# First attention with fp16 parts in the projections, and a new order of the next head's preparation

**Trace summary.** How to read it: one execution, slowest core, us unless ns; L and a number is a source line. 1 busy time by engine, 2 the same in 40 slices (tenths; PEclk the granted TensorE clock), 3 DMA queues, 4 the chain that set the end, 5 groups by cost and what they waited for, 6 DMA issues and landing times. The chain is left out here.

```text
span 2657.1 us, 51743 instructions
## 1 busy us (share of the span) xinstructions
PE 2472.9 (93%) x19976; PEld 1553.2 (58%) x19976; DVE 1901.5 (72%) x3690; ACT 1481.2 (56%) x2662; POOL 1000.0 (38%) x987
## 2 busy tenths in 40 slices
PE   6899999999999999999996999779999997999999
PEld 5577777777777777777763444452232224566665
DVE  5778867778677786777867666547899974855544
ACT  3466666666666666666774443323567775543332
POOL 1255545555455554555564666500011003410000
PEclk7899999999999999999998999875999998999999
DMA  3000000000000000000004446330000001522121
GB/s 111 1 11 7 11 8 1 11 7 11 7 2 11 8 11 7 7 6 7 11 2 159 131 126 130 71 111 1 1 25 25 1 2 43 161 86 65 60 72 49
DMA packets 51834, 105.05 MB, mean 40 GB/s; under 512 B 9288, under 2 KB 13512, under 8 KB 51592
## 3 DMA queue, kind: packets, MB, share of 16 engines
q1 hardware_dynamic: 50376, 100.96, 12.8%
q0 software_dynamic: 1216, 0.79, 0.1%
HBM read 94.84 MB, written 6.68 MB: 38 GB/s over the span
## 5 line engine op out<-in xcount | busy, mean ns | idle before, releaser
L542 POOL TENSOR_TENSOR a_p_lo<-a_p,a_p_hi 128x512 f16<-128x512 f32 (+3 forms) x640 | 650.5, 1022 | 629.9 <-ACT a_p_hi L696 626.5
L771 DVE TENSOR_TENSOR a_s<-a_ps_s,a_neg_rows 128x512 f32<-128x512 f32 (+3 forms) x640 | 386.9, 605 | 129.8 <-PE a_ps_s L616 80.5
L695 ACT ACTIVATE a_p<-a_s 128x512 f32<-128x512 f32 (+3 forms) x640 | 360.3, 563 | 210.9 <-DVE a_s L771 209.8
L629 PE MATMUL a_ps_z<-a_v_hi,a_p_hi 128*128 128x129 f16 x2176 | 398.6, 221 | 3.4 <-DVE a_zn L781 3.4
L631 PE MATMUL a_ps_z<-a_v_hi,a_p_lo 128*128 128x129 f16 x2176 | 397.3, 220 | 0.0
L630 PE MATMUL a_ps_z<-a_v_lo,a_p_hi 128*128 128x128 f16 x2176 | 396.7, 219 | 0.0
L1851 DVE TENSOR_REDUCE a_partial<-a_ps_m 128x1 f32<-128x512 f32 (+3 forms) x640 | 346.3, 603 | 43.1 <-PE a_ps_m L1775 20.6
L745 DVE TENSOR_REDUCE a_partial<-a_ps_aux 128x1 f32<-128x512 f32 (+3 forms) x640 | 361.1, 601 | 0.0
L1832 ACT ACTIVATE a_p<-a_ps_s 128x1024 f32<-128x1024 f32 (+3 forms) x320 | 268.0, 896 | 164.8 <-PE a_ps_s L1802 164.3
L696 ACT ACTIVATE a_p_hi<-a_s 128x512 f16<-128x512 f32 (+3 forms) x640 | 354.3, 554 | 0.0
L629 PEld LDWEIGHTS a_ps_z<-a_v_hi,a_p_hi 128*128 128x128 f16 x2176 | 212.5, 98 | 51.0 <-issue 17.5
(11 more groups left out here) (345 smaller groups left out, 5543.0 us busy)
## 6 DMA issues: line engine op xcount, KB each, us to landing
f_cw<-cw SPq DMA_DIRECT2D x160, 256.0 KB, 4.0
w_stage<-in_f_chunks SPq DMA_DIRECT2D x25, 384.0 KB, 3.2
wa_stage_odd<-in_w_odd SPq DMA_DIRECT2D x10, 640.0 KB, 3.8
f_experts<-in_f_experts SPq DMA_DIRECT2D x8, 512.0 KB, 9.3
f_cw<-cw SPq DMA_DIRECT2D x16, 224.0 KB, 3.1
wa_stage_even<-in_w_even SPq DMA_DIRECT2D x9, 384.0 KB, 2.9
set_wmod<-in_wmod SPq DMA_DIRECT2D x2, 1536.0 KB, 9.0
f_cw<-cw SPq DMA_DIRECT2D x16, 192.0 KB, 2.8
```

Of the source, the lines that this page charges most:

```text
L542: nc.gpsimd.tensor_tensor(p_lo[:, u % PR, c:QB], p32[:, u % EB, c:QB], p_hi[:, u % PR, c:QB], ALU.subtract).then_inc(p_lo_ready, 1)
L629: nc.tensor.matmul(z[:, 0:P + 1], p_hi[:, u % PR, q], v_hi[v][:, kt, 0:P + 1], start=(kt == 0 and t % 2 == 0), stop=False)
L695: nc.scalar.activation(p32[:, u % EB, c:QB], s32[:, u % SR, c:QB], ACT.Exp, scale=scale)
L771: nc.vector.tensor_tensor(s32[:, u % SR, c:QB], ps_s[:, u % SB, c:QB], neg_rows[:, h % 2, qb * QB + c:(qb + 1) * QB], ALU.add).then_inc(s_ ...
```

**Timings so far.**

| what | value |
|---|---|
| time, median of 3 runs | 2661.25 us (2659.09 to 2665.94) |
| profiled execution, its own time | 2658.89 us |
| its span | 2657.1 us |
| mean granted TensorE clock | 0.957 |
| TensorE (PE) busy | 2472.9 us, 93% |
| VectorE (DVE) busy | 1901.5 us, 72% |
| ScalarE (ACT) busy | 1481.2 us, 56% |
| GpSimd (POOL) busy | 1000.0 us, 38% |
| head 0 prepared alone, first matmul to the combined maxima | 47.83 to 94.71 us |
| first attention, about | 47 to 1400 us |

**Reference program.**

```python
q = jnp.einsum('bsd,hed->bhse', x, W_Q)
k = jnp.einsum('bsd,hed->bhse', x, W_K)
v = jnp.einsum('bsd,hed->bhse', x, W_V)
scores = jnp.einsum('bhse,bhme->bhsm', q, k) * scale
scores = jnp.where(causal, jnp.float32(-1000000000.0), scores)
pattern = jax.nn.softmax(scores, axis=-1)
z = jnp.einsum('bhsm,bhme->bhse', pattern, v)
out = jnp.einsum('bhse,hde->bsd', z, W_O)
```

**Modification.** The leading parts and rests of the input and of the Q, K and V weights become fp16. The weights are multiplied by 64 ahead of the split, which is one more GpSimd pass over 512 or 1024 columns in every SPLIT, and the projections' results are multiplied by 1/64 as they are split: ScalarE by its scale, VectorE by a scalar_tensor_tensor in place of a tensor_tensor. The preparation of a head is put in another order: from the second block of tokens on, each QK projection is followed by a share of the maxima of the block before it, and the V projections come one for every two of the last sixteen maxima.

```diff
     def prep(h):
-        items = [("QK", h, which, b) for b in range(NB) for which in "KQ"]
-        if h % 2 == 0:
-            items += [("V", h, tp) for tp in range(NT // 2)]
-        return items + [("MAX", h, qt, kb) for qt, kb in MAXES]
+
+        maxima = [("MAX", h, qt, kb) for qt, kb in MAXES]
+        items, taken = [], 0
+        for b in range(NB):
+            for which in "KQ":
+                items.append(("QK", h, which, b))
+                if b > 0:
+                    share = TPB * b // 2
+                    items += maxima[taken:taken + share]
+                    taken += share
+        rest = maxima[taken:]
+        pairs = [("V", h, tp) for tp in range(NT // 2)] if h % 2 == 0 else []
+        for n, item in enumerate(rest):
+            if pairs and n % 2 == 0:
+                items.append(pairs.pop(0))
+            items.append(item)
+        return items
...
-        self.qk_hi = [m.sb(f"wqk_hi{i}", [P, KC, 2, P], F32R) for i in range(2)]
-        self.qk_lo = [m.sb(f"wqk_lo{i}", [P, KC, 2, P], F32R) for i in range(2)]
-        self.v_hi, self.v_lo = m.sb("wv_hi", [P, KC, 2 * P], F32R), m.sb("wv_lo", [P, KC, 2 * P], F32R)
+        self.qk_hi = [m.sb(f"wqk_hi{i}", [P, KC, 2, P], F16) for i in range(2)]
+        self.qk_lo = [m.sb(f"wqk_lo{i}", [P, KC, 2, P], F16) for i in range(2)]
+        self.v_hi, self.v_lo = m.sb("wv_hi", [P, KC, 2 * P], F16), m.sb("wv_lo", [P, KC, 2 * P], F16)
+        self.scaled = m.sb("scaled", [P, 1024])
...
                     nc.gpsimd.tensor_tensor(wo_gated[:], w[:, -D:], gate64[:], ALU.mult).then_inc(gated, 1)
+                    wide = 1024 if parity else 512
+                    nc.gpsimd.tensor_scalar(scaled[:, 0:wide], w[:, 0:wide], W_SCALE, None, ALU.mult).then_inc(w_scaled, 1)
+                    pool.wait_ge(w_scaled, n + 1)
                     pool.wait_ge(w_hi_ready[parity], (2 + parity) * (i + j + 1 - parity))
-                    nc.gpsimd.tensor_tensor(wqk_lo[parity][:].rearrange("p k c n -> p (k c n)"), w[:, 0:512],
-                                            f32(wqk_hi[parity][:]).rearrange("p k c n -> p (k c n)"), ALU.subtract)
+                    nc.gpsimd.tensor_tensor(wqk_lo[parity][:].rearrange("p k c n -> p (k c n)"), scaled[:, 0:512],
+                                            wqk_hi[parity][:].rearrange("p k c n -> p (k c n)"), ALU.subtract)
...
-                    nc.scalar.activation(out, ps_aux[:, n % AB], ACT.Copy).then_inc(aux_hi, 1)
+                    nc.scalar.activation(out, ps_aux[:, n % AB], ACT.Copy, scale=1.0 / W_SCALE).then_inc(aux_hi, 1)
...
-                    nc.vector.tensor_tensor(lo[:, h % 2, tok], ps_aux[:, n % AB], hi[:, h % 2, tok], ALU.subtract).then_inc(aux_free, 1)
+                    nc.vector.scalar_tensor_tensor(lo[:, h % 2, tok], ps_aux[:, n % AB], 1.0 / W_SCALE, hi[:, h % 2, tok],
+                                                   ALU.mult, ALU.subtract).then_inc(aux_free, 1)
...
-            h_hi = m.sb("h_hi", [P, KC, T], F32R)
-            h_lo = m.sb("h_lo", [P, KC, T], F32R)
+            h_hi = m.sb("h_hi", [P, KC, T], F16)
+            h_lo = m.sb("h_lo", [P, KC, T], F16)
```

More of the change, by code:

```diff
@@ L32, with leading @@
 LOWEST = -3e38
+W_SCALE = 64.0
 def f32(ap):
     return ap.bitcast(F32)
+def leading(ap):
+    return f32(ap) if ap.dtype == F32R else ap
 class Memory:
@@ L180, with __init__ @@
 class Beside:
-    def __init__(self, loads=(), gated=(), splits=()):
-        self.loads, self.gated, self.splits = loads, gated, splits
+    def __init__(self, loads=(), gated=(), splits=(), scales=()):
+        self.loads, self.gated, self.splits, self.scales = loads, gated, splits, scales
     def open(self, nc, m):
@@ L189, in open @@
         self.loaded, self.is_gated, self.hi_ready = m.sem("w_loaded"), m.sem("w_gated"), m.sem("w_hi_ready")
+        self.is_scaled = m.sem("w_scaled")
     def sync(self, sp):
@@ L201, in gpsimd @@
             pool.wait_ge(self.is_gated, len(self.gated))
+        for to, w, factor in self.scales:
+            self.nc.gpsimd.tensor_scalar(to, w, factor, None, ALU.mult).then_inc(self.is_scaled, 1)
+        if self.scales:
+            pool.wait_ge(self.is_scaled, len(self.scales))
         for hi, _, w in self.splits:
@@ L205, in gpsimd @@
             pool.wait_ge(self.hi_ready, n + 1)
-            self.nc.gpsimd.tensor_tensor(lo, w, f32(hi), ALU.subtract)
+            self.nc.gpsimd.tensor_tensor(lo, w, leading(hi), ALU.subtract)
 def norm_phase(nc, name, x, ident, shift_scale, h_hi, h_lo, beside, stats):
@@ L255, in _ @@
                 nc.vector.tensor_tensor(h_lo[:, k, b * QB:(b + 1) * QB], h32[:, n % 2],
-                                        f32(h_hi[:, k, b * QB:(b + 1) * QB]), ALU.subtract).then_inc(lo_ready, 1)
+                                        leading(h_hi[:, k, b * QB:(b + 1) * QB]), ALU.subtract).then_inc(lo_ready, 1)
         @block.tensor
@@ L402, in beside @@
         v = [w[:].rearrange("p k n -> p (k n)") for w in (self.v_hi, self.v_lo)]
-        return Beside([(stage[:], w_odd[0])], splits=[(*qk, stage[:, 0:512]), (*v, stage[:, 512:1024])])
+        scaled = self.scaled
+        return Beside([(stage[:], w_odd[0])], scales=[(scaled[:], stage[:, 0:1024], W_SCALE)],
+                      splits=[(*qk, scaled[:, 0:512]), (*v, scaled[:, 512:1024])])
 def attention0_phase(nc, w, w_even, w_odd, x, h_hi, h_lo, ident_bf, ident_h, mask_q, mask_t, gate_row, stats):
@@ L421, in attention0_phase @@
         m = Memory(nc, ctx, "a0", reuse=True)
-        stage, wqk_hi, wqk_lo, wv_hi, wv_lo = w.stage, w.qk_hi, w.qk_lo, w.v_hi, w.v_lo
+        stage, wqk_hi, wqk_lo, wv_hi, wv_lo, scaled = w.stage, w.qk_hi, w.qk_lo, w.v_hi, w.v_lo, w.scaled
         wo_gated = m.sb("wo_gated", [P, D])
@@ L449, in attention0_phase @@
         w_loaded = [m.sem("w_loaded_even"), m.sem("w_loaded_odd")]
-        gated, w_ready = m.sem("gated"), m.sem("w_ready")
+        gated, w_ready, w_scaled = m.sem("gated"), m.sem("w_ready"), m.sem("w_scaled")
         w_hi_ready = [m.sem("w_hi_ready_even"), m.sem("w_hi_ready_odd")]
@@ L528, in step @@
                     nc.gpsimd.tensor_tensor(wo_gated[:], w[:, -D:], gate64[:], ALU.mult).then_inc(gated, 1)
+                    wide = 1024 if parity else 512
+                    nc.gpsimd.tensor_scalar(scaled[:, 0:wide], w[:, 0:wide], W_SCALE, None, ALU.mult).then_inc(w_scaled, 1)
+                    pool.wait_ge(w_scaled, n + 1)
                     pool.wait_ge(w_hi_ready[parity], (2 + parity) * (i + j + 1 - parity))
-                    nc.gpsimd.tensor_tensor(wqk_lo[parity][:].rearrange("p k c n -> p (k c n)"), w[:, 0:512],
-                                            f32(wqk_hi[parity][:]).rearrange("p k c n -> p (k c n)"), ALU.subtract)
+                    nc.gpsimd.tensor_tensor(wqk_lo[parity][:].rearrange("p k c n -> p (k c n)"), scaled[:, 0:512],
+                                            wqk_hi[parity][:].rearrange("p k c n -> p (k c n)"), ALU.subtract)
                     if parity:
-                        nc.gpsimd.tensor_tensor(wv_lo[:].rearrange("p k n -> p (k n)"), w[:, 512:1024],
-                                                f32(wv_hi[:]).rearrange("p k n -> p (k n)"), ALU.subtract)
+                        nc.gpsimd.tensor_tensor(wv_lo[:].rearrange("p k n -> p (k n)"), scaled[:, 512:1024],
+                                                wv_hi[:].rearrange("p k n -> p (k n)"), ALU.subtract)
                     nc.gpsimd.tensor_tensor(wo_lo[parity][:], wo_gated[:], wo_hi[parity][:], ALU.subtract).then_inc(w_ready, 1)
@@ L667, in step @@
                         act.wait_ge(aux_filled, place["V", 0, NT // 2 - 1] + 1)
-                    nc.scalar.activation(wqk_hi[parity][:].rearrange("p k c n -> p (k c n)"), w[:, 0:512], ACT.Copy).then_inc(w_hi_ready[parity], 1)
+                    nc.scalar.activation(wqk_hi[parity][:].rearrange("p k c n -> p (k c n)"), w[:, 0:512], ACT.Copy,
+                                         scale=W_SCALE).then_inc(w_hi_ready[parity], 1)
                     if parity:
-                        nc.scalar.activation(wv_hi[:].rearrange("p k n -> p (k n)"), w[:, 512:1024], ACT.Copy).then_inc(w_hi_ready[parity], 1)
+                        nc.scalar.activation(wv_hi[:].rearrange("p k n -> p (k n)"), w[:, 512:1024], ACT.Copy,
+                                             scale=W_SCALE).then_inc(w_hi_ready[parity], 1)
                     act.wait_ge(gated, at(place[s], "W") + 2)
@@ L683, in step @@
                     t = slice(2 * s[2], 2 * s[2] + 2)
-                    nc.scalar.activation(v_hi[EVEN][:, t, 0:P], src[:, :, 0], ACT.Copy)
+                    nc.scalar.activation(v_hi[EVEN][:, t, 0:P], src[:, :, 0], ACT.Copy, scale=1.0 / W_SCALE)
                     if s[2] == 0 and h >= 2:
                         act.wait_ge(v_copied, 2 * at(place["VCOPY", h - 1], "VC") + 2)
-                    nc.scalar.activation(v_hi[NEXT_ODD][:, t, 0:P], src[:, :, 1], ACT.Copy).then_inc(aux_hi, 1)
```

(7 more changed lines are left out.)

**Outcome.** New time over old: 0.9968, so close to no change.

The changed kernel takes 2654.25 us (median of 7 runs, 2650.18 to 2661.04) against 2663.46 us before (7 runs beside them): a ratio of 0.9968, 95% interval 0.9955 to 0.9981. About 9 us are won, where 24 were forecast.

A forecast was written before the change was run, and what follows sets the result against it. The prediction took TensorE to bound the first attention and, for head 0's preparation, VectorE. From 2661 us it took 30 for fp16 and 6 for the new order, and added 12 for GpSimd: 2637 us, range 2612 to 2656.

The forecast's parts named there:

- TensorE bounds the first attention: First attention, 160 to 520 us: TensorE is busy 57.5 to 60.0 us of every 60, so only shorter matmuls there shorten the whole.
- The fp16 parts save 30 us in the periods: Q, K and V projections after head 0: fp16 matmuls save some 35 us, counted as 30 because the means hold overlapping tails.
- GpSimd's pass returns 12: GpSimd's added weight scaling in the fifteen SPLITs of the periods delays probability rests and PV; 12 of 39 us reach TensorE.
- The new order saves 6 us at the start: Head 0's preparation: maxima placed in VectorE's gaps while V is projected (busy 6.20 of 12 us) save about 6 us.
- The strongest way to a slower kernel: Projections and PV: opening penalty stays, so fp16 saves only about 13 us, and GpSimd's 39 us shows in full: 2681 us.

**Why the kernel got only 9 us faster.**

The main cause of the small gain is the new order of the preparation: it takes back about 15 of the 23 us that the fp16 parts give. The fp16 parts with the old order ran in 2639.75 us (before: 2662.81), the new order with the old parts in 2682.80, and both together in 2654.25.

**TensorE bounds the first attention: right.** With fp16 in the old order its busy time over ten heads fell by 16.1 us (808.06 to 791.97) and the stretch by 15.8 us (827.17 to 811.38).

**The fp16 parts save 30 us in the periods, and GpSimd's pass returns 12: right in sign, both sized too large.** Net of GpSimd's pass, the stretch from head 0's combined maxima to head 15's fell by 22.3 us (1230.84 to 1208.55), where the two terms had made 18; without the pass it fell by 26.6 us. That this lies near 30 is in part luck. The 30 were cut down from 38 us, the difference of the matmuls' mean durations between float32r and fp16. Some 22 of these 38 stood for the long records of the matmuls that open a float32r group (the matmuls that add up to one projection), and most of that was no time of its own: these records overlap the matmul before them more than others do. From the starts of the matmuls, the medians of the last section give an estimate of 5 us for the openings in the periods and of 18 us for all the other matmuls, each of which became 0.01 to 0.015 us shorter; the remaining 4 us of the 26.6 are not accounted for. The pass costs 4.4 us by the periods and 6.6 us by the total. The 12 us came from the fear that PV would wait longer for the rests of the probabilities. No wait of PV for GpSimd is among the longer ones of TensorE after the change; in ten heads of the kernel before it made 2.7 us, for the loading of PV's weights. Through which wait the pass does cost its 4 to 7 us stays open. The forecast also left out the scaling ahead of the attention, which puts the first projection about 1.2 us later behind the arrival of the first weights.

**The new order saves 6 us at the start and costs nothing else: this step failed.** The forecast saw VectorE idle for half of the stretch in which V of head 0 is projected, and filled that idle time with maxima. With the new order alone, head 0's preparation took 56.86 us instead of 46.88, and with both changes 54.26. VectorE was not idle for want of work: it was waiting its turn in a chain. Nor had TensorE room for the maxima there: in 12 us of V's projections in the kernel before, VectorE worked for 6.20 us, but TensorE for all 12.00. Projections, maxima and output products go through the same three banks in one order, and each engine works through its list in order. A projection's bank comes free only after TensorE (1.3 us), ScalarE (0.6 us) and VectorE (0.7 us), one after the other. In the old order a projection follows a projection, so TensorE fills the next bank while ScalarE and VectorE empty the last; then the maxima run alone and keep VectorE full. In the new order each projection behind the first block of tokens stands among maxima. VectorE runs out of maxima while it waits for ScalarE (1.0 to 1.7 us each time), TensorE runs out of banks (about 1 us each time), and both lose: over the 54.26 us VectorE was busy for 32.25 and TensorE for 36.19. The Trainium skill, in "PSUM — Partial Sum Buffer", section "Engine vs sequencer instructions", says that the queues of ScalarE, VectorE and GpSimd are strictly first in, first out, and that matmuls run in program order; the trace agrees, since VectorE stood for 1.66 us before a rest for which ScalarE was not done, and took two maxima right behind it.

**The forecast gave the order no price in the periods; it has one.** There the new order alone lengthens a period by 0.42 us with V and by 0.87 us without. With the fp16 parts it is 0.22 and 1.04 us, so that a period without V kept 0.20 of the 1.24 us that fp16 gives. Where V was put back together ahead of the last maxima, periods with V rose from 87.24 to 88.93 us: the maxima between Q and K are what costs, and spreading V among the last maxima gives 1.7 us of it back, though at the start it cost 2 to 4 us. The waits moved as well: in ten heads the output products waited for 11.9 us behind maxima, 0.8 us with the old order. That the shared banks carry this price is read from the timeline and the waits; another number of banks was not tried, so this much is argued and not shown by a run.

**The strongest way to a slower kernel**, fp16 keeping the time that the forecast saw at the opening of a group, and GpSimd's pass showing in full, did not come about: the long records went, and the pass was mostly hidden. The way that did work against the change, the order of the list, was not among those considered.

**What to carry to other kernels.**

Idle time of an engine is room for more work only if that work does not lengthen the chain the engine is waiting in: before mixing two kinds of steps that share buffers in one order, walk one buffer from fill to free for each kind and see who runs dry. Where little else runs, as in head 0, steps that pass through three engines did better back to back, so that the engines overlap on successive buffers; short steps of two engines mixed among them used up the buffers. Where other work fills the engines, as in the periods, it depended on the step: maxima between Q and K cost time, V among the last maxima gave some back. When a change has two independent halves, time them alone: here one gave 23 us, the other cost 20 alone and 15 on top of the first, and together they looked like one small gain. And before a longer record is priced as lost time, compare the starts: a matmul's record can overlap the one before it.

**What the runs showed of the hardware that was not expected.**

The long records at the opening of a float32r group were mostly overlap. The profile starts the record of such a matmul only 0.03 us after the start of the matmul before it, where an fp16 matmul starts 0.22 us behind one of 512 columns. So the cost has to be counted from the start of the matmul before the group. Behind a 512-column fp16 matmul, first in the kernel before, then with the fp16 parts in the old order (starts and durations of TensorE's matmuls):

```profile
272.32 0.38 PE L614 MATMUL a_ps_s<-a_q_hi,a_k_lo 128*128 128x512 f16 x1
272.35 0.59 PE L566 MATMUL a_ps_aux<-h_h_hi,wa_wqk_hi 128*128 128x512 f32 x1
272.77 0.40 PE L566 MATMUL a_ps_aux<-h_h_lo,wa_wqk_hi 128*128 128x512 f32 x1
273.00 0.40 PE L566 MATMUL a_ps_aux<-h_h_hi,wa_wqk_lo 128*128 128x512 f32 x1
```

```profile
183.98 0.38 PE L631 MATMUL a_ps_s<-a_q_hi,a_k_lo 128*128 128x512 f16 x1
184.19 0.38 PE L583 MATMUL a_ps_aux<-h_h_hi,wa_wqk_hi 128*128 128x512 f16 x1
184.41 0.38 PE L583 MATMUL a_ps_aux<-h_h_lo,wa_wqk_hi 128*128 128x512 f16 x1
184.63 0.38 PE L583 MATMUL a_ps_aux<-h_h_hi,wa_wqk_lo 128*128 128x512 f16 x1
```

From the first start to the fourth it is 0.68 us against 0.65 (medians of 46 such groups: 0.679 and 0.648). That difference of 0.03 us is what two steps of 0.231 us instead of 0.216 make, so the opening itself cost nothing. Only behind the short 128-column matmul of the mask does an opening cost something:

```profile
339.15 0.22 PE L616 MATMUL a_ps_s<-all_mask_t,all_ident_bf 128*128 128x128 bf16 x1
339.18 0.48 PE L566 MATMUL a_ps_aux<-h_h_hi,wa_wqk_hi 128*128 128x512 f32 x1
339.49 0.40 PE L566 MATMUL a_ps_aux<-h_h_lo,wa_wqk_hi 128*128 128x512 f32 x1
339.72 0.40 PE L566 MATMUL a_ps_aux<-h_h_hi,wa_wqk_lo 128*128 128x512 f32 x1
```

Here it is 0.57 us (median of 60 groups), with the fp16 parts 0.488, which leaves about 0.05 us for the opening. V's matmuls of 256 columns show the same: a step of 0.12 us became one of 0.11, and only an opening behind the mask cost about 0.06 us more. The clock was 1.00 in all of these.

The start of the first attention also moved between executions with the arrival of the first weights, from 33.4 to 37.0 us after the start of the span. Behind that arrival the first projection stood 14.4 us later in the kernel before (33.42 to 47.83 us) and 15.6 us later in the changed one (37.04 to 52.69 us), where GpSimd scales the weights first:

```profile
33.42 0.77 POOL L203 CAST wa_wqk_hi<-wa_stage_odd 128x512 fp32r<-128x512 f32 x1 [31.13 <-DMA wa_stage_odd<-in_w_odd]
```

```profile
37.04 2.97 POOL L210 TENSOR_SCALAR wa_scaled<-wa_stage_odd 128x1024 f32<-128x1024 f32 x1 [34.76 <-DMA wa_stage_odd<-in_w_odd]
```
